# Where ScalarE's turn of four pairs loads its block indices, and what the returned rows of the second half step await

### Which function is being tuned?

```python
def _L0_ffn_ref(x, gate_weight, w1, w2, w3, sw1, sw2, sw3):      # x: [2048, 256]
    scores = softmax(x @ gate_weight.T)                          # 32 experts, 8 groups of 4
    ...                                                          # best 3 groups, then the 6 best experts, weights normed
    for ew1, ew2, ew3, ce in experts:                            # inner width 128
        acc += ce[:, None] * ((silu(x @ ew1.T) * (x @ ew3.T)) @ ew2.T)
    shared = silu(x @ sw1.T) * (x @ sw3.T) @ sw2.T               # inner width 256
    return acc + shared

x = x + 0.5 * _L0_ffn_ref(_layernorm(x), ...)
x = x + _L0_attn_ref(_layernorm(x), ...)                         # 16 heads of 16, chunks of 128, state carried over
x = x + 0.5 * _L0_ffn_ref(_layernorm(x), ...)
return x
```

### What does the change do?

ScalarE keeps two pairs of blocks ahead rather than one before a turn starts, so a turn loads its indices, and then does for each pair the gate, the output copy of two pairs back, and the block copy of two pairs ahead. The order gate, output, block copy is cyclically the same as before; the load stands between a block copy and a gate instead of between an output copy and a block copy.

In the second half step (`f` = 1) a column's last tile is found for each quarter of the tokens (four token tiles) and awaited before that quarter's gathers; the first half step uses the same code. The pace of the second half step's gathers begins three pairs earlier (`NQ - 20` = 44 instead of 47; `NQ - NT` = 48 stays for the first). The first 12 gathers of the second half step go to parts of `back` that the row gathers don't use, and the wait for the last row transpose moves behind them.

```diff
-PACED = NQ - NT, NQ - NT - 1
+PACED = NQ - NT, NQ - 20
...
-                    returned = [back[:, i * H:(i + 1) * H] for i in range(KEEP)] + spared
+                    returned = [back[:, i * H:(i + 1) * H] for i in (*range(NT, KEEP), *range(NT))] + spared
...
-                        def stored(k):
-                            end = pool.value_load(last_of_column[k:k + 1, 0:1], min_val=1, max_val=ST)
+                        def stored(k, q):
+                            at = k * (NT // 4) + q
+                            end = pool.value_load(last_of_column[at:at + 1, 0:1], min_val=1, max_val=ST)
                             hold(pool, s_there, end + 4, s_held)
 
                         pool.wait_ge(s_known, 2)
-                        pool.wait_ge(e_xp, read + NP)
                         for n in range(columns):
                             k = TOPK - 1 - n
-                            stored(k)
                             for i in range(NT):
                                 g = n * NT + i
+                                if i % 4 == 0:
+                                    stored(k, i // 4)
+                                if g == (KEEP - NT if f else 0):
+                                    pool.wait_ge(e_xp, read + NP)
...
                         def pairs(q0, lap, n=RA, first=False, more=True):
-                            column = columns_of(q0 * 2 + 2, 2 * n if more else 2 * n - 2)
+                            column = columns_of(q0 * 2 + 4, 2 * n if more else 2 * n - 4)
                             for i in range(n):
-                                if i < n - 1 or more:
-                                    tile_columns(q0 + i + 1, i + 1, column[2 * i:2 * i + 2])
                                 gate(q0 + i, i)
                                 if i > 1 or not first:
                                     output(q0 + i - 2, (i - 2) % RA, lap - (i < 2))
+                                if i < n - 2 or more:
+                                    tile_columns(q0 + i + 2, i + 2, column[2 * i:2 * i + 2])
 
                         act.wait_ge(s_known, 1)
-                        tile_columns(0, 0, columns_of(0, 2))
+                        column = columns_of(0, 4)
+                        for q in range(2):
+                            tile_columns(q, q, column[2 * q:2 * q + 2])
                         pairs(0, 0, first=True)
...
-                        nc.vector.tensor_reduce(most[:, 0:TOPK], top_slot[:, :].rearrange("p (t k) -> p k t", k=8)[:, 0:TOPK, :],
-                                                AX.X, ALU.max).then_inc(s_own, 1)
+                        nc.vector.tensor_reduce(
+                            most[:, 0:TOPK * NT // 4].rearrange("p (k q) -> p k q", q=NT // 4),
+                            top_slot[:, :].rearrange("p (q t k) -> p k q t", k=8, q=NT // 4)[:, 0:TOPK],
+                            AX.X, ALU.max).then_inc(s_own, 1)
```

### What does the profiler show before the change?

One profiled execution on the slowest core, in us unless ns is written; L12 is line 12 of the kernel. 1 busy time (PEld: TensorE's weight loads), 2 busy tenths in 40 slices (PEclk: granted clock), 3 DMA queues, 4 the chain that ended last, 5 costly groups with the idle time before them and its releaser, 6 DMA issues. The chain is left out here.

```text
span 886.5 us, 16130 instructions
## 1 busy us (share of the span) xinstructions
PE 739.4 (83%) x4554; PEld 591.1 (67%) x4555; DVE 513.6 (58%) x1439; ACT 358.6 (40%) x799; POOL 468.0 (53%) x487
## 2 busy tenths in 40 slices
PE   5797999999999987999999475799999998989500
PEld 5566788888877655777777373578888887755300
DVE  5676954434422568899996469695444432248432
ACT  3261444444445314567666124344444444430000
POOL 4004755555245455788863320575555516577784
PEclk9977999999999999899999655599999999999855
DMA  6782466544345553222240040244444425573334
GB/s 213 305 370 67 144 243 240 200 169 149 107 154 176 204 193 88 73 73 85 84 150 7 38 188 1 65 140 152 155 156 151 148 101 174 162 260 87 93 96 149
DMA packets 43591, 128.79 MB, mean 145 GB/s; under 512 B 8433, under 2 KB 16785, under 8 KB 40721
## 3 DMA queue, kind: packets, MB, share of 16 engines
q1 hardware_dynamic: 25104, 77.76, 23.3%
q0 software_dynamic: 18432, 50.36, 19.5%
HBM read 78.80 MB, written 49.28 MB: 144 GB/s over the span
## 5 line engine op out<-in xcount | busy, mean ns | idle before, releaser
L405 POOL DMA_INDIRECT back<-token_table,slots x192 | 186.6, 972 | 217.2 <-DVE slots L653 96.7
L923 PE MATMUL bank<-w,xt 128*128 x1024 | 246.9, 384 | 17.3 <-ACT xt L501 16.7
L923 PEld LDWEIGHTS bank<-w,xt 128*128 128x128 f32 x1024 | 187.3, 191 | 47.8 <-issue 25.5
L699 DVE TENSOR_TENSOR mids<-mids,bank 128x256 f32<-128x256 f32 x128 | 53.8, 420 | 209.9 <-ACT mids L478 209.9
L501 ACT COPY xt<-ring 128x256 f32 x256 | 91.5, 408 | 116.2 <-issue 63.7
L943 PE MATMUL bank<-w,mids 128*128 x512 | 132.3, 382 | 0.1
L429 POOL DMA_INDIRECT back<-slot_table,combine x76 | 78.2, 1030 | 73.5 <-PE bank L923 55.8
L943 PEld LDWEIGHTS bank<-w,mids 128*128 128x128 f32 x512 | 87.4, 190 | 8.4 <-issue 1.4
L689 DVE COPY ring<-bank 128x512 f32 (+1 forms) x96 | 66.1, 689 | 31.1 <-PE bank L913 30.3
L201 POOL DMA_INDIRECT ring<-slot_table,combine x64 | 65.1, 1017 | 27.1 <-issue 17.4
L478 ACT ACTIVATE mids<-bank 128x256 f32<-128x256 f32 x128 | 48.9, 382 | 71.7 <-PE bank L923 71.5
(11 more groups left out here) (208 smaller groups left out, 1109.0 us busy)
## 6 DMA issues: line engine op xcount, KB each, us to landing
slot_table<-gT SPq DMA_DIRECT2D x32, 512.0 KB, 2.7
slot_table<-ey SPq DMA_DIRECT2D x32, 512.0 KB, 2.6
w<-in_w SPq DMA_DIRECT2D x12, 1024.0 KB, 17.2
slot_table<-w SPq DMA_DIRECT2D x6, 1024.0 KB
token_table<-back SPq DMA_DIRECT2D x8, 512.0 KB, 2.9
back<-token_table,slots POOLq DMA_INDIRECT x192, 2.8
x<-in_x SPq DMA_DIRECT2D x4, 512.0 KB, 6.1
turn_a<-in_turn SPq DMA_DIRECT2D x4, 512.0 KB, 3.7
```

Of the source, the lines that this page charges most:

```text
L405: pool.indirect_dma_start(out=rows[q % RX][:, a * H:(a + 1) * H], out_offset=None, in_=table, in_offset=bass.IndirectOffsetOnAxis(ap=slots ...
L699: nc.vector.tensor_tensor(two(eg[u % 2][:, :]), two(es[u % 2][:, :]), part(u, 1), ALU.mult).then_inc(e_g, 1)
L923: last = nc.tensor.matmul(bH[u % 2][:, a * 2 * I:(a + 1) * 2 * I], xt[u % 2][:, a * H + k * P:a * H + (k + 1) * P], w13[:, bass.ds(expert[ ...
```

### How fast was the old version?

| | |
|---|---|
| median of 3 runs | 886.9 us (885.78 to 891.15) |
| profiled execution, its own time | 888.33 us |
| its span | 886.5 us |
| mean granted TensorE clock | 0.913 |
| PE busy | 739.4 us, 83% |
| VectorE busy | 513.6 us, 58% |
| GpSimd busy | 468.0 us, 53% |
| ScalarE busy | 358.6 us, 40% |

### What happened to the run time?

The edit saved 3.6% of the run time.

The changed kernel took 855.62 us in the median of 10 runs (853.11 to 858.5), the kernel before 888.26 us in 10 runs beside it (885.01 to 891.15): ratio 0.9637, 95% interval 0.9617 to 0.9657. That is 32.6 us less.

The account below looks back on a forecast made before the run. TensorE paces the expert loops except where ScalarE's load delays block copies; GpSimd's gathers bound the end. 886.9 - 22.6 (loops) - 7.6 (gathers) = 856.7 us, with 1.5 allowed for exposed loads: 858 us, range 853 to 868.

Parts of the forecast that it names:

- The stalls and their size: Expert loops: ScalarE's index load delays the block copy; 0.70 us lost per turn with row transposes, 1.85 without.
- The reason for their going: Load of some 2.9 us moved behind the block copy: 13.70 us turns lose nothing, 13.09 us turns still 0.6.
- The sum over the loops: Both expert loops: 11.3 us saved per half step, 22.6 us for two half steps.
- The count of turns: Expert loop of each half step: 11 turns gain 0.70 us each and 3 gain 1.2 each.
- The gathers: End of second half step: pace from pair 44 leaves six fewer gathers, 1.26 us each, saving 7.6 us.
- The quarter columns: Second half step: mainly let gather 0 start early; it may wait a pair or two, which GpSimd can catch up.
- The 18 further loads on GpSimd: GpSimd's extra loads should hide; 1.5 us was allowed in the total for exposed loads.
- The strongest way to the other side: Delayed gate stalls mid transposes like the block copy; 18 loads, over 0.5 us each, eat 7.6 us: about 889 us.

### Why was the prediction right, and which term of it was not?

The prediction was 858 us (853 to 868) against 888 us; measured were 855.62 us.

**Main cause.** The kernel lost time in its expert loops because ScalarE's load of eight block indices took 2.5 to 2.8 us, and the block copy behind it held back TensorE. In the changed kernel the same load takes 0.55 us. The change had moved its first index from `q0 * 2 + 2` to `q0 * 2 + 4`, from 2 past a multiple of four elements to a multiple of four. With the kernel before left as it was and only its indices laid two elements further on, the load took 0.55 us, the turns of four pairs fell from 13.70 and 13.09 us to 13.00 and 11.25, and the kernel took 0.9768 of its time (0.9713 to 0.9823). ScalarE's part of the change alone, move and alignment together, gave 0.9765 (0.9722 to 0.9809). So the alignment is enough for all of the loops' gain, about 21 of 32.6 us.

**The stalls and their size: right.** The prediction read 0.70 us lost in a turn with row transposes and 1.85 in one without, as a load that delays a block copy. Both were gone in full after the change (13.00 and 11.24 us a turn), and TensorE's idle time in the second loop fell from 10.1 us to 0.7.

**The reason for their going: wrong.** The prediction took the load's 2.9 us as a constant of the kernel and the move as what hides it, leaving 0.6 us a turn exposed behind pair 48. The term mis-sized is the load, 0.55 us in place of 2.9 (the idle time ahead of the block copy; the load itself was 2.78 us there), so nothing is exposed, and the three turns behind pair 48 gave 1.8 to 1.9 us each in the second half step and 1.5 to 1.8 in the first, not 1.2. The argument on the move was sound in itself: with the changed kernel's indices laid so that the load was long again (2.62 us in the median), the turns with row transposes lost nothing and those without lost 0.3 to 0.8 us, where 0.6 was forecast. That kernel took 0.9702 (0.965 to 0.9753), against 0.9637 (0.9617 to 0.9657) for the changed one. Either remedy removes most of the stall, which is why a wrong reason gave a right time.

**The sum over the loops: right by luck in part.** Forecast were 11.3 us per half step, 11 turns at 0.70 and 3 at 1.2, and the two loops gave 10.5 and 11.6. The count of turns was wrong too. Of the 11 turns with row transposes the first two lost nothing to the load before (14.52 and 13.10 us in the second half step; 14.54 and 13.09 after the change), one gave 0.6, and the other eight gave 5.1 us in the first loop and 5.6 in the second: together 5.7 and 6.2 us, where 7.7 was forecast. The 3 turns behind pair 48 gave 4.8 and 5.5 us where 3.6 was forecast. The two errors made up for each other.

**The gathers: right.** Forecast were six fewer gathers behind the last up product, 7.6 us. With the gathers' part alone the kernel took 0.9905 (0.9872 to 0.9938), 8.4 us less. In the trace the stretch from the last paced gather to the end fell from 92.1 to 82.9 us. Of this 7.6 us are the six gathers. The rest, 1.6 us, goes with one slow gather fewer: behind the last pace wait there were four over 2 us before (3.65, 3.27, 3.26, 4.84) and three after (3.67, 3.65, 4.83). It is scatter and not the change: with the gathers' part alone there were four again and the stretch was 85.9 us, and over all traces it was 92.1 to 93.9 us with the old pace (three traces, four or five slow gathers) and 82.9 to 85.9 with the new one and the quarters awaited (six traces, three to five).

**The quarter columns: right in kind.** The prediction said that they serve to let gather 0 start early and that a wait of a pair or two is made up. Gather 0 did wait 8.94 us for a store, about a pair beyond the pace (it started at 704.92, and the up product that the pace asks for ended at 701.72), and from gather 20 at the latest the pace held GpSimd back again. With each column awaited whole before its first gather, gather 0 started after 15.43 us of waiting, gather 40 came 2.9 us behind the last up product instead of 0.3, and the kernel took 0.967 (0.9647 to 0.9693), some 3 to 5 us more than the changed one. So 3 to 5 of the gathers' 8 us hang on the quarters.

**The 18 further loads on GpSimd: hidden, as said.** The steps between gathers are 1.26 us at the quarters' starts behind the loop as elsewhere.

**The strongest way to the other side** was that the delayed gate stalls the mid transposes as much as the block copy did. It did not come, even with the long load laid back into the changed kernel: 0.3 to 0.8 us a turn, not 1.85.

### What carries over to other kernels?

Ask of a register load on the critical path why it takes as long as it does, before asking where to put it: here laying the indices two elements further on in their tile gave the loops' whole gain by itself. A change that moves such a load also moves its address, so compare the load's own duration before and after, and vary one of the two at a time. Where two remedies overlap (a shorter load, a load in slack), the time does not tell which worked.

### What did the runs show of the hardware?

In this kernel the time of a load of several indices from an SBUF tile into ScalarE's registers depends on where its first element lies in the tile, at a multiple of four 4-byte elements or 2 past one. The kernel before and the changed kernel, each as it was and with its indices two elements further on, had:

| indices in one load | from a multiple of four | from 2 past one |
|---|---|---|
| 8, in the loop | 0.55 us in the median | 2.53 and 2.62 us in the median (2.1 to 2.9) |
| 8, ahead of the loop | 0.55 to 0.56 us | 1.76 to 1.77 us |
| 6 | 0.75 to 0.77 us | 1.35 us |
| 4 | 0.31 us (0.52 for the execution's first load) | 0.91 to 0.92 us (1.10) |
| 2 | 0.50 us (0.70 for the execution's first load) | 0.50 us (0.70) |

Eight indices are thus 0.07 us each in the one case and 0.31 in the other, in both orders of ScalarE's work, and fewer indices are not always quicker: two or six from a multiple of four take longer than four or eight. TensorE's loads of the same tile, four or eight indices, all from a multiple of four, had a median of 0.59 us in both kernels; four of the 52, all in the first half step's loop, took 1.2 to 2.1 us. The Trainium skill, "DMA: Bandwidth & Descriptors", section "Latency and other measured facts", gives a floor of about 600 ns for a tensor_load; the traces here have 0.31 us for four indices and 0.55 for eight, below that, and the measurement decides.

What stays open: why eight from 2 past a multiple take 2.5 us in the loop and 1.77 ahead of it, and why in the changed kernel the load is longer in the first turns of a loop even at a multiple of four (1.43 us at 573.1 us of its span, 0.88 in the next turn). Neither the kernel before with its indices further on nor the changed kernel with the load in the middle of the first pair shows the latter (0.54 to 0.56 us in those turns). No run was made for offsets of 1 and 3.
